# The block chain moved by four steps and the prologue reordered in an audio block of pooling, attention and experts

## The edit

The expert tiles of a block begin 14 steps before its body b + 2, no longer 10. The block chain that feeds them is moved with them: projection from step 10 to 6, transposes of the normed block from 12 to 9, gate from 13 to 10, expert weights' transpose from 15 to 11, with VectorE's and GpSimd's parts to match. The four products of probabilities and values of a group stand in one step in place of four. The product for the values, and GpSimd's part of it, moves into the body before, for blocks 1 to 3. The masking and limiting of the pattern become a function of their own, `softmax_limit`; before the first expert tile it stands behind the next quotient. ScalarE's twelve shifts of the very first softmax group stand at the head of its body 0. The input of block 1 is loaded before the weight chunks, its difference is taken earlier on GpSimd, and two products for q and k of block 0 come later. The last four weight chunks are prepared one to three steps earlier.

```diff
--- before.py
+++ after.py
@@ -67,9 +67,9 @@
 
 LAST_BODY = BLOCKS + 2
 
-FFN_EARLY = 10
+FFN_EARLY = 14
 TILE_LAG, Y_LAG = 2, 4
-TURN_STEPS = (6, 13, 22)
+TURN_STEPS = (6, 12, 22)
 
 
 def build(nc, a):
@@ -355,7 +355,7 @@
         def v_steps(k, t):
 
             slot, u8 = divmod(24 * k + t, 8)
-            return [(b, g, u8 - 4) for b, g in group_at(slot - 1)] if u8 >= 4 else []
+            return [(b, g, i) for b, g in group_at(slot - 1) for i in range(GH)] if u8 == 5 else []
 
         def ffn_at(k, t):
 
@@ -365,7 +365,7 @@
         POOL_VT, POOL_B1, POOL_DONE = 2, 6, 14
 
 
-        CHUNK_STEPS = (7, 8, 11, 15, 18, 22, 26, 30, 34)
+        CHUNK_STEPS = (7, 8, 11, 15, 18, 21, 24, 28, 31)
 
         def chunk_jobs(k, t):
 
@@ -376,17 +376,21 @@
             jobs = []
             if runs(k + 1):
                 A = {0: ("difT0", a_difT, 0), 1: ("difT1", a_difT, 1), 3: ("sc0", a_tanh, 0), 4: ("sc1", a_tanh, 1),
-                     9: ("xT0", a_xT, 0), 10: ("xT1", a_xT, 1), 11: ("qk0", a_qk_lin, 0), 13: ("qk1", a_qk_lin, 1),
-                     15: ("qk2", a_qk_lin, 2), 20: ("qk3", a_qk_lin, 3)}
+                     11: ("xT0", a_xT, 0), 12: ("xT1", a_xT, 1), 13: ("qk0", a_qk_lin, 0), 14: ("qk1", a_qk_lin, 1),
+                     15: ("qk2", a_qk_lin, 2), 17: ("v0", a_v_act, 0), 18: ("v1", a_v_act, 1), 20: ("qk3", a_qk_lin, 3)}
+                if k < 0:
+                    A = {at: A[at] for at in A if at < 15} | {22: ("qk2", a_qk_lin, 2), 23: ("qk3", a_qk_lin, 3)}
                 if t in A:
                     jobs.append((A[t][0], k + 1, A[t][1], A[t][2]))
             if runs(k):
-                A2 = {1: ("qk4", a_qk_lin, 4), 2: ("qk5", a_qk_lin, 5), 5: ("v0", a_v_act, 0), 6: ("v1", a_v_act, 1)}
+                A2 = {1: ("qk4", a_qk_lin, 4), 2: ("qk5", a_qk_lin, 5)}
+                if k == 0:
+                    A2 |= {5: ("v0", a_v_act, 0), 6: ("v1", a_v_act, 1)}
                 if t in A2:
                     jobs.append((A2[t][0], k, A2[t][1], A2[t][2]))
             if runs(k - 1):
-                Cs = {10: [("pr0", c_proj, 0), ("pr1", c_proj, 1)], 12: [("tT0", c_tT, 0), ("tT1", c_tT, 2)],
-                      13: [("gate", c_gate, 0)], 15: [("wT", c_wT, 1)]}
+                Cs = {6: [("pr0", c_proj, 0), ("pr1", c_proj, 1)], 9: [("tT0", c_tT, 0), ("tT1", c_tT, 2)],
+                      10: [("gate", c_gate, 0)], 11: [("wT", c_wT, 1)]}
                 jobs += [(name, k - 1, sig, i) for name, sig, i in Cs.get(t, [])]
             return jobs
 
@@ -459,6 +463,7 @@
                            (ew, a["wp"]),
                            (prow[:, 0, :], a["sp_row"].to_broadcast([128, C])),
                            (prow[:, 1, :], a["bp_row"].to_broadcast([128, C]))])
+            load_x(1)
             load_chunk(0)
             load_chunk(1)
             sp.wait_ge(pool_prep.sem, POOL_B1)
@@ -504,7 +509,7 @@
                             turn(b, g)
                     if f == 2 * Y_LAG and runs(d - 1):
                         store(d - 1)
-                    if t == 9 and runs(k + 2):
+                    if t == 9 and k >= 0 and runs(k + 2):
                         load_x(k + 2)
                     if t == 5:
                         if k == 0:
@@ -674,7 +679,7 @@
                         last.then_inc(b_sc_ps.sem, 1)
 
 
-                    for bv, g, i in v_steps(k, t - 1):
+                    for bv, g, i in v_steps(k, t):
                         V, P = vt[bv % 2], patT[:].bitcast(bf16)
                         if i == 0:
                             pe.wait_ge(*v_lin.at(bv, g - 1))
@@ -696,6 +701,17 @@
         def _(sc):
             S = nc.scalar
 
+            def shift(b, g, first, n):
+
+                sc.wait_ge(*b_front.at(b, NF * g + B_NEG))
+                if first == 0:
+                    sc.wait_ge(*b_front.at(b, NF * (g - 2) + B_R))
+                shifted, scores = ai[(g + b) % 2], sint[(g + b) % 2]
+                for i in range(first, first + n):
+                    last = S.activation(shifted[:, i, :], scores[:, i, :], ACT.Relu, bias=nmax[:, i:i + 1])
+                if first + n == UNITS:
+                    last.then_inc(b_sub.sem, 1)
+
             def body(k, par):
                 for t in range(STEPS):
                     d, f = ffn_at(k, t)
@@ -705,6 +721,8 @@
                         sc.wait_ge(*d_y_ps.at(d, f - RING))
                         S.activation(u[f % RING][:], B_G[:, 0:COLS], ACT.Gelu_apprx_sigmoid, scale=1.0 / WSCALE
                                      ).then_inc(d_u.sem, 1)
+                    if k == 0 and t == 0:
+                        shift(0, 0, 0, UNITS)
                     for name, b, _, _ in misc_jobs(k, t):
                         B_M = free_banks[misc_bank[name, b]]
                         if name == "difT0":
@@ -780,7 +798,7 @@
                             S.copy(wT32[cp][:], B_M[0:EXPERTS, 0:COLS]).then_inc(c_wT.sem, 1)
                             S.activation(wTs[cp][:], B_M[0:EXPERTS, 0:COLS], ACT.Copy, scale=-1.0 / WSCALE
                                          ).then_inc(c_wT.sem, 1)
-                    if t == 14 and runs(k - 1):
+                    if t == 10 and runs(k - 1):
                         sc.wait_ge(*c_dve.at(k - 1, C_D))
                         S.activation(gt[:], gd[:], ACT.Tanh, scale=0.5).then_inc(c_tanh.sem, 1)
                     if runs(d):
@@ -796,14 +814,8 @@
                     if t % 8 in SHIFT_STEPS:
                         for b, g in front_at(k, t):
                             part, n = SHIFT_STEPS.index(t % 8), UNITS // len(SHIFT_STEPS)
-                            sc.wait_ge(*b_front.at(b, NF * g + B_NEG))
-                            if part == 0:
-                                sc.wait_ge(*b_front.at(b, NF * (g - 2) + B_R))
-                            shifted, scores = ai[(g + b) % 2], sint[(g + b) % 2]
-                            for i in range(part * n, part * n + n):
-                                last = S.activation(shifted[:, i, :], scores[:, i, :], ACT.Relu, bias=nmax[:, i:i + 1])
-                            if part == len(SHIFT_STEPS) - 1:
-                                last.then_inc(b_sub.sem, 1)
+                            if b + g > 0:
+                                shift(b, g, part * n, n)
 
                     if t % 8 == 7:
                         for b, g in front_at(k, t):
@@ -920,19 +932,25 @@
                 step(G.tensor_scalar(wp[:], ew, 127.0, -128.0, ALU.min, ALU.max))
                 assert n_prep[0] == POOL_DONE, n_prep[0]
 
+            def v_pool(b):
+
+                def row(j):
+                    return vrow[:, j, :].unsqueeze(1).to_broadcast([128, 4, C])
+                pool.wait_ge(*a_v_act.at(b, 1))
+                G.tensor_tensor(vf[:], vf[:], row(0), ALU.mult).then_inc(a_v_lin.sem, 1)
+                pool.wait_ge(*a_v_lin.at(b, 0))
+                G.tensor_tensor(vf[:], vf[:], row(1), ALU.add).then_inc(a_v_lin.sem, 1)
+                pool.wait_ge(*a_v_lin.at(b, 1))
+                pool.wait_ge(*a_v_dve.at(b - 1))
+                G.tensor_scalar(v8[:], vf[:], 1.0, 1.0, ALU.mult, ALU.mult).then_inc(a_v_lin.sem, 1)
+
             def body(k, par):
                 for t in range(STEPS):
-                    if t == 7 and runs(k):
-
-                        def row(j):
-                            return vrow[:, j, :].unsqueeze(1).to_broadcast([128, 4, C])
-                        pool.wait_ge(*a_v_act.at(k, 1))
-                        G.tensor_tensor(vf[:], vf[:], row(0), ALU.mult).then_inc(a_v_lin.sem, 1)
-                        pool.wait_ge(*a_v_lin.at(k, 0))
-                        G.tensor_tensor(vf[:], vf[:], row(1), ALU.add).then_inc(a_v_lin.sem, 1)
-                        pool.wait_ge(*a_v_lin.at(k, 1))
-                        pool.wait_ge(*a_v_dve.at(k - 1))
-                        G.tensor_scalar(v8[:], vf[:], 1.0, 1.0, ALU.mult, ALU.mult).then_inc(a_v_lin.sem, 1)
+                    if t == 6 and runs(k - 1):
+                        pool.wait_ge(*c_dve.at(k - 1, C_VAR))
+                        G.tensor_tensor(crstd[:], cvar[:], negh[:], ALU.pow).then_inc(c_rstd.sem, 1)
+                    if t == 18 and runs(k + 1) and k >= 0:
+                        v_pool(k + 1)
                     if t % 8 == 7:
                         for b, g in front_at(k, t):
                             pool.wait_ge(*b_back.at(b, NB * g + B_RS4))
@@ -940,7 +958,9 @@
                             for i in range(UNITS - SHARE):
                                 last = G.tensor_scalar(ee[:, i, :], ee[:, i, :], rs4[:, i:i + 1], 1.0, ALU.mult, ALU.mult)
                             last.then_inc(b_t4.sem, 1)
-                    if t == 20 and runs(k + 2):
+                    if t == 8 and k == 0:
+                        v_pool(0)
+                    if t == 20 and k >= 0 and runs(k + 2):
                         differences(k + 2)
                     if t == 6 and runs(k + 1):
```

(48 more changed lines are left out.)

## The computation

```python
def tok(x, w):                       # pool pairs of frames, softmax-weighted
    window = jnp.stack([x[:, i::2, :][:, :187, :] for i in range(2)], axis=2)
    weights = softmax(einsum('bnpc,cd->bnpd', window, w), axis=2)
    return sum(weights * window, axis=2)

def log_int_softmax(x, scale):       # integer softmax, output a power of two
    x_int = x / scale
    x_int = x_int - max(x_int)
    x0_int = floor(-0.6931 / scale)
    x_int = maximum(x_int, 30 * x0_int)
    q = floor(x_int / x0_int); r = x_int - x0_int * q
    z = r * (r + b_int) + c_int
    exp_int = maximum(floor(z * exp2(30 - q)), 0)
    ratio = round(sum(exp_int) / maximum(exp_int, 1))
    big = floor(log2(ratio)) ; big += where(ratio - exp2(big) >= exp2(big - 1), 1, 0)
    return where((big >= 16) | (exp_int == 0), 0, exp2(-clip(big, 0, 15)))

def attn(x):                         # 12 heads of 16; fq = round and clip to 8 bits
    q, k, v = split(fq(x @ fq_weight(w_qkv).T + b_qkv))
    p = log_int_softmax(fq(q @ k.T * 16 ** -0.5), s_attn)
    return fq(fq(p @ v) @ fq_weight(w_proj).T + b_proj)

def ffn(x):                          # all 16 experts computed, the top 4 weighted
    t = x * rsqrt(mean(x * x) + eps) * scale
    w = softmax(top_k(t @ gate_w.T + gate_b, 4)) / 4
    h = swiglu(einsum('th,ehf->tef', t, w1) + b1)
    return x + einsum('teh,te->th', einsum('tei,eih->teh', h, w2) + b2, w) * 4

h = tok(x, L0_tok_w)                 # x: (64, 375, 192) -> (64, 187, 192)
h = h + attn(layernorm(h))
h = h + ffn(layernorm(h))
```

## Baseline

| what | value |
|---|---|
| time, median of 3 runs | 554.05 us (553.2 to 554.69) |
| the profiled execution's own time | 553.19 us |
| span in the trace, slowest core | 551.4 us (cores 545.7 to 551.4) |
| TensorE matmul busy | 398.3 us, 72% |
| VectorE busy | 416.0 us, 75% |
| ScalarE busy | 361.2 us, 66% |
| GpSimd busy | 154.9 us, 28% |
| chain that ended last, by engine | VectorE 39%, TensorE 25%, ScalarE 16%, issue 9%, DMA 6%, GpSimd 4% |

### Profiler output for the unedited kernel

One profiled execution on the slowest core, in us unless ns is written; L12 is line 12 of the kernel. 1 busy time (PEld: TensorE's weight loads), 2 busy tenths in 40 slices (PEclk: granted clock), 3 DMA queues, 4 the chain that ended last, 5 costly groups with the idle time before them and its releaser, 6 DMA issues.

```text
span 551.4 us, 7413 instructions; the slowest of 8 cores (545.7 to 551.4 us)
## 1 busy us (share of the span) xinstructions
PE 398.3 (72%) x2340; PEld 257.9 (47%) x2340; DVE 416.0 (75%) x657; ACT 361.2 (66%) x770; POOL 154.9 (28%) x175
## 2 busy tenths in 40 slices
PE   1456225156431879998869998985988996999996
PEld 0223112023211446665546665653656765667775
DVE  4712898979998798979977999799899845554442
ACT  1056587989773788886747979783685754545552
POOL 1072373544856040307051111335020403100000
PEclk9986655555555879999779999987999999799999
DMA  4606134052402054131200443312055260054310
GB/s 132 137 22 214 42 88 126 18 142 75 124 1 44 2 130 100 59 89 41 57 2 17 125 112 85 75 43 44 5 127 120 68 136 0 2 116 136 76 40 22
DMA packets 52722, 41.26 MB, mean 75 GB/s; under 512 B 33802, under 2 KB 50122, under 8 KB 52554
## 3 DMA queue, kind: packets, MB, share of 16 engines
q1 hardware_dynamic: 51628, 40.54, 29.9%
q10 hardware_dynamic: 1056, 0.26, 0.2%
HBM read 32.42 MB, written 1.28 MB: 61 GB/s over the span
## 4 chain that ended last, share of the span: by engine, by line
DVE 39%; PE 25%; ACT 16%; issue 9%; DMA 6%; POOL 4%; SPq 1%; ACTq 0%; DVEq 0%; POOLq 0%
PE bank L626 13%; PE bank L655 8%; DVE ee L1145 6%; DVE rsum L1153 5%; ACT ai L804 4%; DVE uring L1264 3%; DVE rmax L1119 3%; DVE q L1017 3%; ACT ee L818 2%; DVE pat L1173 2%; ACT sint L834 1%; DVE th L1017 1%; DVE pf L1017 1%; POOL crstd L962 1%; DMA res<-recip 1%
## 5 line engine op out<-in xcount | busy, mean ns | idle before, releaser
L655 PE MATMUL bank<-w,uring 128*128 128x192 f32 x576 | 113.7, 337 | 0.0
L626 PE MATMUL bank<-tT,w1h 128*128 128x384 f16 x384 | 99.0, 341 | 9.2 <-ACT uring L706 8.2
L655 PEld LDWEIGHTS bank<-w,uring 128*128 128x128 f32 x576 | 100.5, 197 | 7.0 <-issue 0.9
L626 PE MATMUL bank<-tT,w1l 128*128 128x384 f16 x384 | 97.5, 337 | 0.0
L941 POOL TENSOR_SCALAR ee<-ee,rs 128x187 f32<-128x187 f32 x96 | 49.8, 537 | 128.5 <-DVE rs L1157 128.5
L1268 DVE SCALAR_TENSOR_TENSOR uring<-lring,uring 128x384 f32<-128x384 f32 x96 | 55.1, 574 | 24.3 <-ACT lring L793 16.2
L706 ACT ACTIVATE uring<-bank 128x384 f32<-128x384 f32 x96 | 46.5, 484 | 38.8 <-PE bank L626 38.5
L626 PE MATMUL bank<-tT,w1hR 128*128 128x384 f16 x192 | 64.8, 338 | 0.0
L791 ACT ACTIVATE lring<-bank 128x384 f32<-128x384 f32 x96 | 46.9, 488 | 27.3 <-PE bank L626 21.4
L804 ACT ACTIVATE ai<-sint,nmax 128x187 f16<-128x187 int8 x144 | 51.5, 438 | 3.2 <-DVE nmax L1017 3.2
L793 ACT ACTIVATE lring<-lring 128x384 f32<-128x384 f32 x96 | 50.2, 523 | 3.0
(11 more groups left out here) (172 smaller groups left out, 726.6 us busy)
## 6 DMA issues: line engine op xcount, KB each, us to landing
lring<-w_rows SPq DMA_DIRECT2D x96, 96.0 KB, 3.0
wring<-w_rows SPq DMA_DIRECT2D x96, 96.0 KB, 2.9
lring<-in_w SPq DMA_DIRECT2D x4, 768.0 KB, 4.8
uring<-in_w SPq DMA_DIRECT2D x4, 768.0 KB, 5.0
w<-in_w SPq DMA_DIRECT2D x1, 2304.0 KB, 10.5
x<-in_x SPq DMA_DIRECT2D x8, 192.0 KB
ee<-in_wqk SPq DMA_DIRECT2D x1, 960.0 KB, 7.8
out<-res SPq DMA_DIRECT2D x8, 96.0 KB
```

The costliest lines, as they stand in the source:

```text
L626: last = mm(ps[:, 0:COLS], w[:, col:col + 128], T[:, j, :], start=n == 0, stop=n == 4)
L655: last = mm(o, slot_cols(u[t3 % RING][:, :], s), w2[:, t3, :], start=False, stop=t3 == TILES - 1, skip_group_check=True)
```

## On the chip

The kernel now needs 0.71% more time.

The changed kernel takes 558.43 us (median of 15 runs) against 553.84 us for the kernel before, run beside it. The ratio is 1.0071 with a 95% interval of 1.0048 to 1.0095: it is slower by 0.7%, some 4 us, where 12 us less was forecast.

What follows compares the result with a forecast made beforehand. The prediction took the kernel as bound by the scores-to-softmax chain in the prologue, VectorE during attention and TensorE in the tail. Its terms, -5.7 - 10.5 + 4.6 = -11.6 us, gave 542 us, range 532 to 549.

Steps and rivals of the forecast that it cites:

- The step that failed: Softmax slots: late limit, four value products at once and GpSimd's earlier values change order but little work; counted as nothing.
- The prologue: Before the first softmax: shifts at the body's head start the quotient at about 51.3, 5.7 us earlier, taken in full.
- The move: Expert tiles four steps earlier: 10.5 us less in the tail, 4.6 us more on VectorE beside attention.
- The way to slower that was named: Middle stretches: waits on ScalarE's conversions and GpSimd's power cost 4 us per block, ending at 558 us; slower 0.06.

## Afterwards

### Why the prediction was wrong

Stages are told by the twelve exponentials on VectorE, one for each softmax group: a distance is the time from the start of one to the next, as the median of eight cores, and distances 1 to 3 lie ahead of the first expert tile.

**The main cause.** The changed kernel is slower because TensorE stands at the value products until the transposed pattern has landed (43.7 us in seven waits, 10.7 before), with the last scores of the next softmax group behind them in its program. Every slot ahead of the first expert tile so becomes one chain: limit, transpose, products, last scores, next maximum. With only the products of two of the three groups moved behind those scores the kernel took 545.8 us, ratio to the kernel before 0.9866 against 1.0071 for the change as it was. That is 2.05% or 11 us, where the forecast missed by 16. It can be more than the change itself lost this way, as the kernel before also had the products ahead of the scores, with 10.7 us of waits. What made the old wait long was above all the later limit: with only the limit put back the wait was 20.3 us in all and the time 550.4 us, 1.16% or 6 us less by the ratios. Three steps' earlier conversion on ScalarE was not it: with the products spread as before, the conversion late and the limit still late, the time was 563.4 us.

**The step that failed.** The prediction said that the limit behind the quotient, the four products at once and the values' earlier work on GpSimd "change the order but little of the work; I count nothing for them". Little work is right, nothing is not: on engines that run in order, the place of an operation that waits is a cost for all that stands behind it. Distances 1 to 3 went from 81.1 to 95.4 us, and the two just behind the start of a block's tiles (5 and 8) from 27.7 and 27.3 to 34.6 and 32.4. For those two the limit stood where it was, but the transpose queued behind the expert weights' rows, which SyncE now issues from step 10, the transpose at 12. The queue of SyncE in the changed kernel, core 0 (start us, us, queue, line, operation):

```profile
187.99 3.70 SPq L492 DMA_DIRECT2D lring<-w_rows  x6
191.79 4.35 SPq L499 DMA_TRANSPOSE patT<-pat  x1
```

The limit had ended at 188.28; the transpose was issued 3.5 us later and took 4.35 us in its own row. Putting the products behind the scores took 3.3 and 2.3 us off these two distances. Nor is it shown that this queue is the whole of it. With the tiles started 10 steps early again the transpose of the third block was issued 0.03 us behind the limit, TensorE did not wait for it, and distance 8 was still 31.9 us. There GpSimd's values for the next block, which the prediction also counted at nothing, fell beside VectorE's pattern operations: one pair took 4.20 us in place of 0.96, and the limit 2.06 in place of 1.55. The order in SyncE's queue was not tried alone.

**The prologue, forecast at 5.7 us.** Mis-sized: 2.1 us at the first exponential (62.3 to 60.2). The timeline of the changed kernel, core 0, first ScalarE and then VectorE:

```profile
43.94 4.20 ACT L711 ACTIVATE ai<-sint,nmax 128x187 f16<-128x187 int8 x12 [0.56 <-DVE nmax L1035]
...
55.45 0.33 ACT L741 ACTIVATE th<-bank 128x192 f32<-128x192 f32 x1 [1.30 <-PE bank L553]
```

```profile
48.18 0.86 DVE L1035 TENSOR_SCALAR q<-ai,consts 128x2244 f16<-128x2244 f16 x1 [4.27 <-ACT ai L711]
...
55.81 0.76 DVE L1095 SCALAR_TENSOR_TENSOR th<-th,dif 128x576 f32<-128x576 f32 x1 [3.79 <-ACT th L741]
...
59.56 2.56 DVE L1163 SCALAR_TENSOR_TENSOR ee<-ee,consts,q 128x2244 f32<-128x2244 f32 x1 [0.62 <-ACT ee L830]
```

The quotient starts at 48.18 in place of 57.01, even earlier than forecast. But taking this in full because all later softmax work hangs behind the quotient was the wrong step: in VectorE's program the norm of block 1 stands between quotient and exponential, and it waits 3.79 us for ScalarE's tanh. The shifts now stand ahead of ScalarE's copies of the next block's difference, which start at 48.05 as they did before the change, and TensorE's pooling products and the tanh follow from these.

**The move, forecast at 10.5 us less in the tail and 4.6 us more on VectorE beside attention.** Both are near. From the last exponential to the end it is 13.1 us less (128.9 to 115.8). With the start of the tiles put back to 10 steps the tail grew by 8.7 us, so 4.4 of the 13.1 are not the move's. The fourth distance, where the first tiles run, shrank by 4.6 us, and the time was 561.5 us; the four steps are worth 4.1 us by the ratios, where the sum had 5.9. That the 4.6 us come out to the digit is in part luck: on the profiled cores VectorE was busy 36.2 us in that distance against 33.4 with the tiles at 10 steps, 2.8 us more, and the rest is waiting. Windows from the last exponential to the end (us, then busy us and instructions of TensorE, its weight loads, VectorE, ScalarE and GpSimd, granted clock, DMA share, GB/s), first before, then with the change:

```profile
422.07:551.40 129.33, 117.02 (x722) 86.14 (x720) 67.35 (x134) 66.14 (x138) 12.65 (x13) 0.97 0.29 69
```

```profile
440.09:555.50 115.41, 102.89 (x649) 76.61 (x647) 62.78 (x125) 60.25 (x126) 12.67 (x13) 0.98 0.32 66
```

73 matmuls fewer are 4.6 tiles of 16, for 13.9 us on these two cores (before, core 3; changed, core 0).

**The way to slower that was named.** It had 558 us and the measurement is 558.4, but that is luck, as it is not by its mechanism: it put 4 us more into the middle stretch of each of the four blocks, from the projection's wait for ScalarE and from GpSimd's power ahead of its scaling. The three of these stretches that lie between exponentials (distances 4, 7 and 10) went from 43.4, 47.2 and 42.4 to 42.8, 43.3 and 42.8 us. The loss is in the slots around them.

**What stays open.** With the products behind the scores, distances 1 to 3 still take 88.4 us against 81.1. On the profiled core VectorE is then busy for 80.8 us in place of 72.3 and idle for 7.5 in place of 8.8, so its longer operations make up all of that difference; GpSimd is busy for 50.8 us in place of 43.7. No run brought that time back: with GpSimd's values held until after the third quotient VectorE was busy for 77.9 us, but idle for 10.0 (limit early as well), and the time rose from 545.3 to 549.3 us. The weight chunk that moved from step 22 to 21 puts its copy on GpSimd ahead of the scaling and no longer behind it; with the products behind the scores the scaling of the third slot starts 1.3 us behind the reciprocal, so little can be in that. What makes up the rest of distances 5 and 8, and why the spread products were slower than the bunched ones, was not found.

### What to carry to other kernels

Before an operation that waits for a DMA is reordered, list what stands behind it on its engine, and follow the first of these to the next wait elsewhere: here two score matmuls that take 0.36 us together carried the whole chain. An operation that feeds a transfer (the limit, 1.55 us) is worth more early than its length says, since the transfer's 4.7 us, from its issue to the start of the products that wait for it, hide only if its reader has other work in front. And when engine time in a region goes up by only a few us while the region grows by 14, look for a new chain and not for new work.

### What the runs showed of the hardware

Some of VectorE's operations get longer while GpSimd runs operations with two tensors: the limit's pair took 4.52 us beside GpSimd's two operations for the values and 1.56 us with these held back, the exponential then 4.83 in place of 2.55, while the sum's reduction kept its 2.49 us. In the stretch ahead of the first expert tile, from the first to the fourth exponential, VectorE was busy 76.93 us in place of 72.27 for one operation less, and 80.80 once its waits for the scores were gone. The Trainium skill, page "SBUF — State Buffer", section "Who interferes with whom", says that VectorE instructions in a mode that uses two ports, or with two inputs in SBUF, contend with GpSimd (those with two inputs only where GpSimd reads SBUF), that the one which starts second blocks fully, and that a tensor reduction does not contend on trn2; the durations above agree with all three kinds. Nor is the loss one-sided: GpSimd's own second operation took 3.94 us in place of 1.80 when the exponential was in front.
